# Attention and second normalising of an audio tower layer: one written step order per engine

## The edit

The rounds and the list after them are replaced by four written lists, one per engine, that run from the first turned tile to the router's last product. Each name is a step and its number a tile (`turn`, `qk`, `v`, `score`, `probs`, `mix`, `mask`, `exp`, `centre`, `scale`, `attend`, `oturn`, `out`, `add`, `rturn`, `logit`) or a quarter (the letters, `mean`, `dev`, `onorm`, `oint`, `omean`, `odev`, `ovar`, `ofac`, `oabs`, `oround`, `oroot`, `xroot`, `xmean`, `xnorm`). The output projection, its additions and the router's products go by tile, with turned tiles copied one at a time into four buffers. PSUM banks are shared by name: a step that takes the bank waits until the last user's data has been read. The second normalising gets semaphores of its own.

```diff
-PE_WITHIN = {1: "d2", 2: "s1", 5: "d3", 6: "s2", 9: "s3"}
-ACT_WITHIN = {-1: "f1", 0: "g1", 3: "f2", 4: "g2", 6: "f3", 7: "g3"}
-DVE_WITHIN = {-2: "e1", -1: "f1 a2", 0: "g1 b2 c2", 1: "h1 s1 d2", 2: "e2 r1 a3", 3: "f2 b3 c3", 4: "g2 d3", 5: "e3 h2 s2", 6: "r2 f3",
-              7: "g3", 8: "h3 s3", 9: "r3"}
-POOL_WITHIN = {-2: "e1", -1: "a2", 0: "c2", 2: "e2 a3", 3: "c3", 5: "e3"}
-AFTER_ATTENTION = """c0 c1 c2 d0 d1 c3 d2 e0 d3 e1 f0 f1 g0 e2 e3 f2 g1 h0 f3 g2 t0 h1 o0 h2 g3 t1 x0 o1 t2 h3 y0 x1 o2
-    t3 y1 x2 o3 y2 y3 x3""".split()
+PE_ORDER = """turn0 turn1 qk0 turn2 v0 qk1 score0 turn3 qk2 qk3 score1 d2 score2 probs0 v1 score3 mix0 turn4 v2 turn5 qk4 probs1 mix1 turn6 qk5
+    score4 v3 probs2 s1 turn7 qk6 probs3 mix2 score5 v4 mix3 qk7 score6 d3 v5 probs4 score7 mix4 v6 probs5 s2 probs6 mix5 turn8 v7
+    turn9 qk8 turn10 probs7 qk9 mix6 score8 turn11 qk10 mix7 score9 v8 mean0 turn12 qk11 score10 v9 dev0 probs8 turn13 qk12 score11
+    mix8 v10 probs9 turn14 qk13 score12 mix9 v11 probs10 s3 turn15 mean1 qk14 probs11 v12 mix10 score13 qk15 mix11 score14 oturn0 dev1
+    probs12 oturn1 probs13 mean2 oturn2 v13 oturn3 mix12 out0 dev2 mix13 v14 probs14 score15 mix14 out1 v15 probs15 oturn4 out2 oturn5
+    out3 mix15 out4 oturn6 oturn7 out5 oturn8 oturn9 oturn10 mean3 out6 dev3 out7 out8 oturn11 rturn0 out9 out10 rturn1 logit0 rturn2
+    logit1 rturn3 logit2 out11 logit3 rturn4 oturn12 logit4 oturn13 out12 out13 oturn14 out14 oturn15 out15 rturn5 rturn6 logit5
+    rturn7 logit6 rturn8 logit7 rturn9 logit8 logit9 rturn10 rturn11 logit10 logit11 rturn12 rturn13 logit12 rturn14 logit13 rturn15
+    logit14 logit15""".split()
+ACT_ORDER = """turn0 turn1 qk0 mask0 v0 qk1 mask1 turn2 turn3 qk2 mask2 qk3 mask3 f1 exp0 exp1 g1 probs0 v1 f2 exp2 turn4 v2 qk4 probs1 turn5
+    mask4 g2 qk5 mask5 v3 probs2 turn6 exp3 qk6 mask6 probs3 turn7 exp4 v4 qk7 mask7 exp5 v5 probs4 exp6 v6 probs5 f3 probs6 turn8
+    exp7 turn9 qk8 turn10 mask8 qk9 mask9 v7 probs7 g3 qk10 mask10 exp8 turn11 v8 qk11 mask11 exp9 turn12 v9 probs8 qk12 exp10 mask12
+    turn13 v10 probs9 qk13 exp11 mask13 onorm0 turn14 probs10 v11 qk14 mask14 turn15 exp12 v12 probs11 oint0 qk15 mask15 exp13 oturn0
+    probs12 oturn1 oturn2 v13 onorm1 probs13 oturn3 exp14 v14 probs14 onorm2 oint1 exp15 v15 probs15 oturn4 oint2 oturn5 oturn6 oturn7
+    oturn8 oturn9 oturn10 oturn11 onorm3 rturn0 rturn1 rturn2 oint3 rturn3 rturn4 oturn12 oturn13 oturn14 oturn15 rturn5 rturn6 rturn7
+    rturn8 rturn9 rturn10 rturn11 rturn12 rturn13 rturn14 rturn15""".split()
+DVE_ORDER = """a2 e1 a3 b2 c2 scale0 f1 d2 scale1 g1 e2 v0 scale2 f2 h1 v1 scale3 g2 attend0 b3 v2 attend1 s1 c3 r1 scale4 v3 attend2 d3 scale5
+    attend3 v4 scale6 s2 e3 v5 scale7 attend4 f3 r2 v6 h2 omean0 attend5 g3 v7 attend6 scale8 s3 h3 attend7 scale9 v8 odev0 scale10 v9
+    ovar0 omean1 scale11 attend8 v10 ofac0 attend9 v11 r3 scale12 odev1 oabs0 attend10 scale13 oround0 attend11 omean2 ovar1 v12 odev2
+    ofac1 scale14 attend12 v13 ovar2 oabs1 ofac2 add0 attend13 v14 scale15 oabs2 oround1 add1 attend14 add2 v15 oround2 add3 xmean0
+    add4 attend15 omean3 add5 odev3 add6 ovar3 xnorm0 ofac3 add7 add8 xmean1 oabs3 add9 add10 xnorm1 oround3 add11 xmean2 add12 add13
+    add14 xnorm2 add15 xmean3 xnorm3""".split()
+POOL_ORDER = """mask0 e1 a2 mask1 mask2 mask3 a3 c2 centre0 centre1 e2 centre2 centre3 mask4 mask5 c3 mask6 centre4 centre5 mask7 centre6 e3
+    centre7 mask8 mask9 centre8 mask10 centre9 mask11 centre10 oroot0 mask12 centre11 mask13 centre12 mask14 oint0 centre13 mask15
+    oroot1 centre14 oroot2 oint1 centre15 oint2 xroot0 oroot3 xroot1 oint3 xroot2 xroot3""".split()
 
 
 def follow(order, steps):
 
     for step in order:
-        if step[0] in steps:
-            steps[step[0]](int(step[1:]))
-
-
-
-PE_ROUND = "project_qk+1 turn+2 turn_probs-2 within score+0 project_v+0 mix-2"
-ACT_ROUND = "take_qk+1 take_probs-2 exps-1 mask_act+1 spread_v+0 turned+2 within"
-DVE_ROUND = "attend-3 within scale+0 spread_v+0"
-POOL_ROUND = "centre-1 mask_pool+1 within"
-
-
-LEADS = range(-3, 3)
-
-
-def rounds(order, steps, within={}, within_steps={}):
-
-    order = [w.replace("+", " ").replace("-", " -").split() for w in order.split()]
-    for n in range(-max(LEADS), TILES - min(LEADS)):
-        for name, *lead in order:
-            if name == "within":
-                follow(within.get(n, "").split(), within_steps)
-            elif 0 <= n + int(lead[0]) < TILES:
-                steps[name](n + int(lead[0]), (n + int(lead[0])) % AB)
+        name = step.rstrip("0123456789")
+        if name in steps:
+            steps[name](int(step[len(name):]))
+
+
+def tile_steps(**steps):
+
+    return {name: (lambda t, f=f: f(t, t % AB)) for name, f in steps.items()}
...
+        HALF = TILES // 2
+        psO = [PS[5][:, 256:256 + D]] * HALF + [PS[1][:, 0:D], PS[3][:, 0:D]] * (HALF // 2)
+        psX = [psT] * HALF + [PS[2][:, 0:KC * P].rearrange("p (k n) -> p k n", k=KC)] * HALF
+        psMean = PS[7][:, 276:276 + QT]
+        psDev = PS[7][:, 280:280 + QT]
+        psL = PS[6][:, 256:256 + TILES * E]
...
+            reader = {}
+
+            def bank(name, *released):
+
+                if reader.get(name):
+                    pe.wait_ge(*reader[name])
+                reader[name] = released
...
-                free(pe, s_attended, t)
+                bank("mixed", s_attended, t + 1)
...
-            rounds(PE_ROUND, {"project_qk": project_qk, "project_v": project_v, "turn": turn_tile, "score": score,
-                              "turn_probs": turn_probs, "mix": mix}, PE_WITHIN, {"d": batch_var, "s": scale_layouts})
-
-            copied = [None, None]
-
-            def turn_out(pair):
-                if copied[pair % 2]:
-                    pe.wait_ge(*copied[pair % 2])
-                for t in range(2):
-                    last = turn(2 * pair + t, psT2[pair % 2][:, t])
-                last.then_inc(s_o_turned, 1)
-                copied[pair % 2] = s_oT, pair + 1
-
-            def project_out(q):
-                pe.wait_ge(s_quantised, TILES // QT + q + 1)
-                turn_out(2 * q)
-                turn_out(2 * q + 1)
-                for t in tiles_of(q):
-                    pe.wait_ge(s_oT, t // 2 + 1)
+            def out_mean(q):
+                pe.wait_ge(s_o_means, q + 1)
+                bank("mixed", s_o_mean_read, q + 1)
+                mm(psMean, const(C_MEAN, P), SM[:, 0, QT * q:QT * (q + 1)], start=True, stop=True).then_inc(s_o_mean, 1)
+
+            def out_dev(q):
+                pe.wait_ge(s_o_squares, q + 1)
+                bank("mixed", s_var["batch2"], q + 1)
+                mm(psDev, const(C_MEAN, P), SM[:, 1, QT * q:QT * (q + 1)], start=True, stop=True).then_inc(s_o_square_mean, 1)
+
+            def turn_out(t):
+                pe.wait_ge(s_o_quantised, t // QT + 1)
+                bank("turned", s_oT, t + 1)
+                turn(t, psT).then_inc(s_o_turned, 1)
+
+            def project_out(t):
+                pe.wait_ge(s_oT, t + 1)
+                if t < HALF:
+                    bank("scores", s_h_new, t + 1)
+                else:
                     free(pe, s_h_new, t - 1)
-                    for k in range(KC):
-                        last = mm(psO[t % 2], XQT[:, t // 2 % 2, t % 2, k, :], TO[:, k, :], start=k == 0, stop=k == KC - 1)
-                    last.then_inc(s_o_made, 1)
-
-
-            def turn_rows(pair):
-                pe.wait_ge(*copied[pair % 2])
-                for t in range(2):
-                    for k in range(KC):
-                        last = nc.tensor.transpose(psT2[pair % 2][:, t, k, :], X[:, 2 * pair + t, k * P:(k + 1) * P], const(C_IDENT, P))
+                    pe.wait_ge(s_qk_taken, TILES)
+                    pe.wait_ge(s_v_spread, TILES)
+                for k in range(KC):
+                    last = mm(psO[t], XQT[:, t % QT, k, :], TO[:, k, :], start=k == 0, stop=k == KC - 1)
+                last.then_inc(s_o_made, 1)
+
+            def turn_rows(t):
+                pe.wait_ge(s_normed["row2"], t // QT + 1)
+                if t < HALF:
+                    bank("turned", s_x2T, t + 1)
+                else:
+                    free(pe, s_x2T, t)
+                    pe.wait_ge(s_pT, TILES)
+                for k in range(KC):
+                    last = nc.tensor.transpose(psX[t][:, k, :], X[:, t, k * P:(k + 1) * P], const(C_IDENT, P))
                 last.then_inc(s_x2_turned, 1)
-                copied[pair % 2] = s_x2T, pair + 1
-
-            def logits(q):
+
+            def logits(t):
                 pe.wait_ge(s_misc_in, 48)
-                pe.wait_ge(s_normed["row2"], q + 1)
-                turn_rows(2 * q)
-                turn_rows(2 * q + 1)
-                for t in tiles_of(q):
-                    pe.wait_ge(s_x2T, t // 2 + 1)
-                    for k in range(KC):
```

(169 more changed lines are left out.)

15 lines of the change are left out of this document (7 added, 8 removed).

## The computation

```python
patches = patchify(x)                      # (64, 30, 640): 64 examples of 30 tokens
h = layernorm(patches @ tok_W + tok_b) * gamma + beta       # D = 256
a = layernorm(h)
# bitlinear(x, w): x normalised over (tokens, channels) of an example, rounded to 8 bits by row,
#                  times w rounded to -1, 0, 1
q, k, v = bitlinear(a, w_q), bitlinear(a, w_k), bitlinear(a, w_v)    # 16 heads of 16
o = softmax(q @ k.T * 0.25) @ v            # within an example
h = h + bitlinear(o, w_o)
n = layernorm(h)
p = softmax(n @ gate_w.T + gate_b)         # 8 experts, 2 picked for each token
out = h + sum(p[e] * (relu(n @ w1[e] + b1[e]) @ w2[e] + b2[e]) for the 2 picked e)
```

## Baseline

| | |
|---|---|
| median of 3 runs | 526.18 us (526.08 to 528.83) |
| profiled execution: its time | 526.26 us |
| profiled execution: its span | 524.4 us |
| mean granted TensorE clock | 0.877 of full |
| TensorE busy | 423.3 us (81%) |
| VectorE busy | 252.1 us (48%) |
| ScalarE busy | 182.0 us (35%) |
| GpSimd busy | 227.8 us (43%) |
| chain that ended last | PE 68%, DVE 18%, ACT 4%, POOL 4%, issue 3% |

### Its profile

The page is one execution under the profiler, slowest core; times in us unless marked ns, Lnnn a source line. Parts: engine busy times, 40 slices in busy tenths (PEclk is TensorE's granted clock), DMA queues, the critical chain, the costliest instruction groups (busy, mean ns, idle before and its releaser), DMA issues.

```text
span 524.4 us, 12211 instructions
## 1 busy us (share of the span) xinstructions
PE 423.3 (81%) x4064; PEld 382.1 (73%) x4065; DVE 252.1 (48%) x668; ACT 182.0 (35%) x525; POOL 227.8 (43%) x267
## 2 busy tenths in 40 slices
PE   5995386889723585049999999999999999999991
PEld 4884275777611374038999999999999999999990
DVE  1898969876968864963133222332223322233210
ACT  0013547788344231000523333233332333323330
POOL 1134544566233110364344555545555545555522
PEclk9998558899955575569999999999999999999997
DMA  8559600000190219701111212121211222211210
GB/s 310 172 181 413 253 3 2 4 4 4 30 293 0 80 62 237 253 1 30 22 32 32 40 27 34 34 40 32 40 24 31 39 36 39 31 31 33 32 18 0
DMA packets 25181, 39.08 MB, mean 75 GB/s; under 512 B 3228, under 2 KB 19228, under 8 KB 24892
## 3 DMA queue, kind: packets, MB, share of 16 engines
q1 hardware_dynamic: 18044, 29.85, 16.9%
q0 software_dynamic: 7104, 8.79, 10.1%
HBM read 30.63 MB, written 8.91 MB: 75 GB/s over the span
## 4 chain that ended last, share of the span: by engine, by line
PE 68%; DVE 18%; ACT 4%; POOL 4%; issue 3%; DMA 1%; ACTq 0%; SPq 0%; DVEq 0%; POOLq 0%
PE PS L633 25%; PE PS L641 24%; PE PS L429 5%; DVE ST L910 3%; PE PS L538 2%; PE PS L587 2%; PE PS L622 2%; PE PS L611 1%; DVE SM L944 1%; PE PS L527 1%; POOL SM L826 1%; POOL X L849 1%; PE PS L486 1%; PE PS L516 1%; DVE H L1004 1%
## 5 line engine op out<-in xcount | busy, mean ns | idle before, releaser
L633 PEld LDWEIGHTS PS<-XGT,H 128*128 128x128 f32 x1184 | 137.8, 192 | 3.4 <-issue 1.6
L633 PE MATMUL PS<-XGT,H 128*128 128x128 f32 x1184 | 138.3, 275 | 1.2 <-ACT XGT L762 1.2
L867 POOL DMA_INDIRECT out<-Y,SIDX x37 | 88.0, 2377 | 103.7 <-issue 82.8
L1228 DVE TENSOR_TENSOR Y<-PS,B 128x256 f32<-128x256 f32 x37 | 15.7, 424 | 161.8 <-PE PS L641 161.8
L762 ACT ACTIVATE XGT<-PS 128x256 f32<-128x256 f32 x37 | 14.2, 384 | 190.5 <-PE PS L622 190.5
L641 PE MATMUL PS<-W,HT 128*128 x304 | 68.8, 379 | 0.0
L641 PE MATMUL PS<-W,QI 128*128 x288 | 65.1, 379 | 0.0
L1236 DVE COPY H<-W 128x2048 f32 x37 | 45.4, 1228 | 36.4 <-PE PS L633 33.6
L641 PEld LDWEIGHTS PS<-W,HT 128*128 128x128 f32 x304 | 56.4, 190 | 6.9
L641 PEld LDWEIGHTS PS<-W,QI 128*128 128x128 f32 x288 | 53.3, 190 | 6.5
L826 POOL TENSOR_TENSOR SM<-SM,CO 128x4 f32<-128x4 f32 x20 | 21.5, 1078 | 75.0 <-DVE SM L917 75.0
(11 more groups left out here) (162 smaller groups left out, 522.9 us busy)
## 6 DMA issues: line engine op xcount, KB each, us to landing
W<-in_w SPq DMA_DIRECT2D x16, 1024.0 KB, 11.3
W<-in_xp SPq DMA_DIRECT2D x16, 320.0 KB, 2.9
normed_rows<-X SPq DMA_DIRECT2D x4, 512.0 KB, 2.9
out<-H SPq DMA_DIRECT2D x4, 480.0 KB, 7.7
W<-in_attn_w SPq DMA_DIRECT2D x1, 1024.0 KB, 8.9
B<-in_b SPq DMA_DIRECT2D x1, 1024.0 KB, 19.8
W<-in_wt SPq DMA_DIRECT2D x1, 640.0 KB, 3.9
XG<-normed_rows,SIDX POOLq DMA_INDIRECT x37, 2.8
```

Source lines behind the costliest of these rows:

```text
L633: last = mm(psH[u][half][:, h, :], WB[:, u, k, c:c + P], XGT[:, u, k, :], start=k == 0, stop=k == KC - 1)
L867: pool.indirect_dma_start(out_rows, bass.IndirectOffsetOnAxis(ap=SIDX[:, 1, u:u + 1], axis=0), Y[:, u, :], None, bounds_check=B * NP - 1, ...
```

## A guess before measuring

ScalarE was taken to limit the attention rounds and a relay between engines the stretch behind them. 9 + 38 - 61 = -14 us, less 1 us for copies and handshakes, gave 513 us, 505 to 522 in 8 of 10 cases.

## On the chip

The edit saved 3.0% of the run time.

The changed kernel takes 510.83 us (median of 4 runs, 508.16 to 511.06) against 526.13 us for the kernel before in the same comparison: a ratio of 0.970, 95% interval 0.964 to 0.976. It is about 15 us faster. The profiled execution's span is 509.2 us, of 524.4 before; its mean granted TensorE clock is 0.889, of 0.877. VectorE is busy 255.9 us (50%), ScalarE 186.5 us (37%), TensorE 427.5 us (84%).

The account below looks back on a forecast made before the run.

Parts of the forecast that it names:

- A shift at the bias addition reaches the end nearly whole: Router and experts after the bias addition at 202.47 us: untouched, so a shift there should reach the end nearly whole.
- Attention ends about 9 us later: Attention rounds: ScalarE, the limit, gets 7 us normalising and 3 us scaling and copies, little fitting gaps; end near 150.
- 38 us where 61 stood: Last attended tile to bias addition: about 24 us to the last output product, some 14 us turned rows and router products.
- What the gain was ascribed to: Quarters 0 to 2 of second normalising and first output tiles enter the rounds; additions, moments, router products spread over the rest.
- Less 1 us for split turned copies and the extra handshakes: Last term of the sum: 1 us taken off the -14 us for split turned copies and extra handshakes, giving 513 us.
- The strongest way to the other side: 12 later rounds each stall 2 us on a step written too early or shared score bank: 537 us; slower 0.07.

## Review

### Why the prediction was right in its time and half wrong in its reason

The main cause of the 15 us is the order of the output and router's steps. In the kernel before they stood behind the second normalising of all quarters and ran by quarter as a relay, in which each engine waited for another: the first output product started at 162.9 us, 21.9 us behind the last attended tile, and from 150.9 to 187.6 us TensorE was busy 13.7 us. Written tile by tile among the last attended tiles and the last quarter's normalising, the output products start at 134.8 us, and TensorE is busy 29.2 us of the same 36.7. The two orderings of output and router's steps together are worth 21 us at the start of the router's bias addition (15.3 and 5.7), 19 us by the whole times; pulling the second normalising of three quarters into the attention is worth 6 to 7; the new form of the steps and the new attention order cost 10 to 12.

The parts, from kernels that differ by one group of steps each. The last column is the difference of the ratios to the kernel before, times 526.13 us; it rests on all runs, the marks on one profiled execution each (the one with the mark of 208.6 took 531.97 us, the slowest of five with a median of 529.73, so that mark is late):

| from, to | bias addition | step at the mark | step in the whole time |
|---|---|---|---|
| before, new steps in the old order | 202.5 to 211.8 | +9.3 | +6.4 |
| then written order of the attention alone | 211.8 to 214.9 | +3.1 | +3.6 |
| then second normalising of quarters 0 to 2 among the attention tiles | 214.9 to 208.6 | -6.3 | -7.0 |
| then output steps by tile, from the last attended tiles on and among the last quarter's normalising | 208.6 to 193.3 | -15.3 | -12.1 |
| then router's products of tiles 0 to 4 between output products | 193.3 to 187.6 | -5.7 | -6.8 |

Each step is measured on top of those above it; in another sequence the sizes could differ.

Point by point:

- **"A shift at the bias addition reaches the end nearly whole": right.** What follows the router's bias addition took 321.5 to 321.9 us in all eight kernels that were profiled.
- **"Attention ends about 9 us later": right in size, wrong in cause.** It ended 9.8 us later. The prediction took ScalarE for the limit because it showed 17.1 us busy of 20 from 100 to 120 us, VectorE 15.4; in the windows before and behind it VectorE had been ahead already (17.6 against 13.5 us, 15.7 against 13.6). It then added up ScalarE's new work, some 10 us, and that was right in itself: from the first to the last attended tile ScalarE's busy time rose by 10.4 us. But so did the stretch, by 10.4 us, and ScalarE stayed idle for 17.7 us of it as before. VectorE's busy time rose by 17.1 us and its idle time fell from 11.6 to 5.0; the difference of the two is the 10.4. An operation of 0.42 us a tile added to VectorE (5.9 us of busy time in the stretch) lengthened it by 4.2 us, one of 0.40 us added to ScalarE (2.6 us of busy time, since its operations overlap) by 1.3. The step that failed is reading the future limit off one present window: the change also gives VectorE moments, factors, maxima, rounding and additions, and the prediction summed only ScalarE's share. That this sum came to the right 9 us is luck.
- **"38 us where 61 stood": right.** It is 36.7 us. The prediction's split, about 24 us to the last output product and 14 us of turned rows and router's products behind it, is near what the chain shows: the last output product ends at 171.8, 20.9 us after the last attended tile, and 15.8 us follow. (The router's products of before came in three last blocks of four tiles, from 189.16, 192.68 and 197.15 us on, not in two.)
- **What the gain was ascribed to: right in its parts, without their shares.** The prediction named the normalising and the first output tiles pulled into the rounds, and additions, moments and router's products spread over the rest. With the normalising pulled in and the output left by quarter behind the attention, the kernel took 529.7 us, still 0.6% slower than before. So the first part alone gives no gain; the order of the output and router's steps does.
- **"Less 1 us for split turned copies and the extra handshakes": not seen as such, and the new steps are not that cheap by themselves.** In the sum as measured, 9.8 + 36.7 - 61.4 = -14.9 us, nothing is left over for it. With the old order kept and the new steps in it, the kernel took 535.0 us, 1.2% slower than before, and the bias addition came 9.3 us later. Part of that is clock: the last 12 tiles' turned rows and router's products took 13.3 us before (189.2 to 202.5), with a stretch at full clock, and 17.0 us there (194.8 to 211.8) at half clock. By estimate 2.7 of these 3.7 us are the clock, since the last four tiles of before took 5.3 us at half clock, and three times that is 16.0. Another part, some 7 us, lies between the first and the last output product (25.8 us before, 32.9 there), where VectorE's additions waited 9.8 us for a product instead of 3.1: the output products of tiles 0 to 7 had one place in PSUM instead of two. Which part of the 7 us is this, and what the new steps cost within the written order, no run took apart.
- **The strongest way to the other side did not come.** The prediction's risk was a stall of 2 us in each round, where a step written too early holds up its engine, or on the bank that scores and output tiles share. From 75 to 141 us no wait of TensorE's products, VectorE or ScalarE was longer than 1.6 us (GpSimd's went up to 5.5, without the others waiting for it that long), and TensorE waited once, 1.1 us, for an addition on the shared bank.

The time came out right because both sizes were: the 23 us saved behind the attention from a reading of the tail that the trace bears out (24.7 measured), the 9 us by luck.

### What to carry to other kernels

Cutting steps finer and reordering them are two changes: here the new steps cost 6 to 9 us alone, and paid only with an order in which TensorE had other tiles' work while one tile was with ScalarE or VectorE. A written order is a whole: its attention part alone was 3 to 4 us slower than the old rounds. To know which engine will limit a stage after work is moved into it, add the moved work of each engine to that engine's busy time over the whole stage, not in one window: here 17.1 us on VectorE with 11.6 us idle against 10.4 us on ScalarE with 17.7 us idle. On the chip, put one small operation on each engine in turn and see whose shows, and compare what shows with the busy time that it added, not with its duration.

### What the hardware showed unexpectedly

TensorE's granted clock did not stay up while TensorE was busy. Windows of the kernel before, around its three last blocks of turned rows and router's products (stretch, length, busy us of PE, PEld, DVE, ACT and POOL, granted clock as a share of full, DMA share, GB/s):

```profile
188.00:190.00 2.00, 1.85 (x9) 1.56 (x10) 1.59 (x5) 0.00 (x0) 0.00 (x0) 0.50 0.75 250
...
191.00:193.00 2.00, 2.00 (x20) 2.00 (x20) 0.73 (x7) 0.50 (x1) 1.01 (x1) 1.00 0.00 0
193.00:195.00 2.00, 1.75 (x13) 1.51 (x11) 1.80 (x7) 1.08 (x2) 0.00 (x0) 0.80 0.00 0
195.00:197.00 2.00, 2.00 (x12) 2.00 (x11) 0.00 (x0) 0.00 (x0) 0.00 (x0) 0.50 0.59 196
197.00:199.00 2.00, 2.00 (x10) 1.76 (x11) 0.00 (x0) 0.62 (x2) 0.00 (x0) 0.50 0.94 241
```

The clock has risen to its full level (2.4 GHz) by 191, is back at half (1.2 GHz) by 195 and stays there with TensorE shown busy all the time. The router's products of four tiles took 1.82 us at the first level (from 190.87 on) and 3.43 us at the second (from 198.94 on). The Trainium skill, "TensorE: Matmul & The Clock Gate", Part 1, says that the gate sets the clock by how busy the array has been recently; this trace does not agree if busy is what the profile counts, for in the changed kernel too the clock was 0.50 from 160 to 187 us with TensorE busy 23.2 of 27 us. These stretches hold mostly the router's small products and turned tiles; whether the kind of work is the reason, no run here tried.
